# One pool of seven PSUM banks for all score and dense units of a fused attention and FFN block, and rearranged first and last stages

**Trace summary.** The page is one execution under the profiler, slowest core; times in us unless marked ns, Lnnn a source line. Parts: engine busy times, 40 slices in busy tenths (PEclk is TensorE's granted clock), DMA queues, the critical chain, the costliest instruction groups (busy, mean ns, idle before and its releaser), DMA issues.

```text
span 2166.8 us, 43669 instructions
## 1 busy us (share of the span) xinstructions
PE 2077.0 (96%) x17136; PEld 836.7 (39%) x17136; DVE 1696.8 (78%) x3094; ACT 1499.5 (69%) x2867; POOL 1008.6 (47%) x578
## 2 busy tenths in 40 slices
PE   4899999999999999999999999999999999999988
PEld 2123333344433434334343443434343343434345
DVE  7978998787887887878787887878878788877143
ACT  3299888766777667776777767776677766767532
POOL 2849269432866157472584427761475704300000
PEclk8689999999999999999999999999999999999999
DMA  5101200010010200111001200002001110000000
GB/s 179 33 9 37 82 19 26 26 67 21 16 34 20 89 16 9 35 58 49 16 25 26 83 25 17 28 16 96 11 17 36 31 57 16 16 9 28 1 1 39
DMA packets 40428, 76.87 MB, mean 35 GB/s; under 512 B 15024, under 2 KB 19488, under 8 KB 37280
## 3 DMA queue, kind: packets, MB, share of 16 engines
q1 hardware_dynamic: 35040, 51.02, 8.2%
q0 software_dynamic: 5184, 23.07, 2.8%
HBM read 46.27 MB, written 25.17 MB: 33 GB/s over the span
## 4 chain that ended last, share of the span: by engine, by line
PE 79%; DVE 13%; ACT 5%; issue 2%; DMA 0%; POOL 0%; SPq 0%; POOLq 0%; ACTq 0%; DVEq 0%
PE unit_banks L723 25%; PE unit_banks L587 21%; PE o_bank L632 19%; DVE maxima L987 8%; PE unit_banks L736 5%; PE unit_banks L659 4%; ACT probs L814 3%; PE unit_banks L597 2%; PE unit_banks L647 1%; DVE hT L1056 1%; DVE h0T L1059 1%; DVE stats L1133 1%; PE unit_banks L640 0%; ACT work L856 0%; ACT work L855 0%
## 5 line engine op out<-in xcount | busy, mean ns | idle before, releaser
L987 DVE TENSOR_REDUCE maxima<-unit_banks 128x1 f32<-128x512 f32 x2048 | 1307.4, 684 | 326.2 <-PE unit_banks L587 321.3
L814 ACT ACTIVATE probs<-unit_banks 128x512 f32<-128x512 f32 x2048 | 1118.7, 599 | 540.3 <-PE unit_banks L597 536.5
L587 PE MATMUL unit_banks<-k_stack,q_stack 48*128 48x512 f16 x2048 | 660.3, 392 | 26.0 <-DVE maxima L987 22.4
L597 PE MATMUL unit_banks<-q_stack,k_stack 50*128 50x512 f16 x2048 | 657.3, 387 | 6.3 <-ACT probs L814 4.2
L632 PE MATMUL o_bank<-probs,v_pair 128*32 128x256 f32 x8192 | 565.4, 388 | 0.5
L723 PE MATMUL unit_banks<-h0T,w 128*128 128x512 f16 x2048 | 480.1, 380 | 0.0
L1385 POOL TENSOR_TENSOR attn<-o_rows_sb,rden 128x256 f32<-128x256 f32 x63 | 39.2, 622 | 787.9 <-DVE rden L1000 774.3
L587 PEld LDWEIGHTS unit_banks<-k_stack,q_stack 48*128 48x128 f16 x2048 | 155.1, 94 | 525.9 <-DVE maxima L987 273.5
L632 PEld LDWEIGHTS o_bank<-probs,v_pair 128*32 128x32 f32 x8192 | 207.5, 109 | 297.0 <-issue 216.9
L723 PEld LDWEIGHTS unit_banks<-h0T,w 128*128 128x128 f16 x2048 | 189.4, 98 | 222.8 <-issue 33.1
L597 PEld LDWEIGHTS unit_banks<-q_stack,k_stack 50*128 50x128 f16 x2048 | 155.5, 93 | 46.3 <-ACT probs L814 37.0
(11 more groups left out here) (148 smaller groups left out, 1664.0 us busy)
## 6 DMA issues: line engine op xcount, KB each, us to landing
rows<-in_x POOLq DMA_DIRECT2D x8, 1024.0 KB, 5.9
q_stack<-q_scratch SPq DMA_DIRECT2D x128, 64.0 KB, 2.0
k_stack<-k_scratch SPq DMA_DIRECT2D x128, 64.0 KB, 2.0
work<-in_xT SPq DMA_DIRECT2D x7, 1024.0 KB, 6.9
q_scratch<-parts POOLq DMA_DIRECT2D x14, 512.0 KB, 3.3
k_scratch<-parts POOLq DMA_DIRECT2D x14, 512.0 KB, 3.2
out<-rows SPq DMA_DIRECT2D x7, 1024.0 KB, 4.9
q_stack<-q_scratch SPq DMA_DIRECT2D x128, 32.0 KB, 1.9
```

The source lines that it names most:

```text
L587: nc.tensor.matmul(units.out(unit), q_stack[row:row + STACK, r, t * P:(t + 1) * P], k_stack[row:row + STACK, r, half * 512:(half + 1) * 51 ...
L597: nc.tensor.matmul(units.out(unit), k_stack[row:end, r, kt * P:(kt + 1) * P], q_stack[row:end, r, half * 512:(half + 1) * 512], start=True ...
L814: nc.scalar.activation(probs[:, 2 * (kt % 2) + h, half * 512:(half + 1) * 512], units.out(unit), ACT.Exp, scale=exp_regs[2 * (n % PAIRS) + ...
L987: nc.vector.reduce_max(maxima[:, v // T % 2, h * T + t, half:half + 1], units.out(unit), AXIS_X)\
```

**Starting point.**

| what | value |
|---|---|
| time, median of 3 (lowest to highest) | 2164.18 us (2163.97 to 2168.8) |
| the profiled execution: its own time, its span | 2168.84 us, 2166.8 us |
| TensorE busy | 2077.0 us (96%) |
| VectorE busy | 1696.8 us (78%) |
| ScalarE busy | 1499.5 us (69%) |
| GpSimd busy | 1008.6 us (47%) |
| chain that ended last | PE 79%, DVE 13%, ACT 5%, issue 2% |
| granted TensorE clock, 0 to 60 us and 60 to 100 us | 0.82 and 0.55 |
| VectorE and TensorE busy from 200 to 340 us | 130.53 and 132.77 of 140 us |

**Reference program.**

```python
# x (8, 1024, 256), 16 heads of 16
def attention(x, w_qkv, b_qkv, w_lepe, b_lepe):
    qkv = (x @ w_qkv.T + b_qkv).reshape(b, n, 3, H, D).transpose(2, 0, 3, 1, 4)
    q, k, v = qkv[0], qkv[1], qkv[2]
    q, k = apply_rope(elu(q) + 1), apply_rope(elu(k) + 1)
    attn = softmax(einsum('bhnd,bhmd->bhnm', q, k) * scale)
    out = einsum('bhnm,bhmd->bhnd', attn, v)          # heads joined to 256 columns
    return out + depthwise_conv3(v, w_lepe) + b_lepe

def ffn(x, k0, k1, k2, s0, s1, s2):                   # dense(k, h) = h @ where(k, 1, -1)
    h = relu(s0 * dense(k0, concat([x, -x]))) * 2     # 256 -> 1024
    h = relu(s1 * dense(k1, h)) * 2                   # 1024 -> 1024
    return s2 * dense(k2, h)                          # 1024 -> 256

x = layernorm(x + attention(x, ...))
x = layernorm(x + ffn(x, ...))
```

**Modification.** The rings are gone. A program that runs when the kernel is built walks through the units in TensorE's order with an estimated duration of every write and read, and gives each unit the one of seven banks that by this estimate has been free longest; S, T and dense units all draw from these seven. Some dense units are dealt to other steps (the projections and some pieces of the FFN's middle layer to every second step), and the making of the FFN's weights on ScalarE is spread over chosen steps. At the start TensorE first makes 14 transposes, the load of x comes later, the K halves are stored from ScalarE's queue, the Q stacks are read back before the K ones, V is added and the first weights are made at other places of VectorE's order. At the end GpSimd adds seven eighths of the last attention output before the last pair is there, the layernorm is made in halves, and the second normalisation of the batch before comes later.

```diff
-START_OPS = (7, 8, 15, 16)
...
-WEIGHTS_AT = 8
+WEIGHTS_AT = tuple(s for s in range(10, BATCH) if s % T in (1, 4, 5, 6, 7) and not 22 <= s <= 26)[:2 * KF + KF // 2]
...
 def k_at(c):
-    return K_AT.get(c, 32)
+    return K_AT.get(c, 28)
+def spacing(c):
+    return 1 if c == 1 else 2
...
+WARM_UP = 14
...
-        deal(b + Q_AT, proj_units(c, 0))
+        for i, unit in enumerate(proj_units(c, 0)):
+            deal(b + Q_AT + spacing(c) * i, [unit])
         deal(b + scale_at(c, 0), [("scale", c, 0)])
-        deal(b + k_at(c), proj_units(c, 1))
+        for i, unit in enumerate(proj_units(c, 1)):
+            deal(b + k_at(c) + spacing(c) * i, [unit])
...
-            deal(b + 26, hidden_units("L1", m, 0, range(3)))
+            deal(b + 26, hidden_units("L1", m, 0, range(1)))
+            for i, piece in enumerate(piece for u in hidden_units("L1", m, 0, range(1, 3)) for piece in pieces_of(u)):
+                at[b + 29 + 2 * i].append(piece)
...
-            deal(b + 74, hidden_units("L1", m, 1, range(6, KF)))
+            for i, piece in enumerate(piece for u in hidden_units("L1", m, 1, range(6, KF)) for piece in pieces_of(u)):
+                at[b + 71 + 2 * i].append(piece)
...
-    rings = {"S": (0, 1, 4), "T": (2, 3), "": (5, 6, 4, 0, 1, 2, 3)}
     for u in START_UNITS:
-        yield u, rings[""], True, True
-    rings[""] = (5, 6)
+        yield u, True, True, True
     for v in range(T + LEAD):
         if v == T + 1:
-            yield ("max rows", 0), rings[""], True, True
+            yield ("max rows", 0), True, True, True
         for h in range(2):
             for half in range(2):
-                yield ("S", v, h, half), rings["S"], True, True
-    for s in range(STEPS):
-        if s == BATCH:
-            rings = {"S": (0, 1), "T": (2, 3), "": (4, 5, 6)}
+                yield ("S", v, h, half), True, True, True
+    for s in range(STEPS + 1):
         for h in range(2):
             for half in range(2):
                 if s + T + LEAD < STEPS:
-                    yield ("S", s + T + LEAD, h, half), rings["S"], True, True
-                yield ("T", s, 1 - h, half), rings["T"], True, True
+                    yield ("S", s + T + LEAD, h, half), True, True, True
+                if s < STEPS:
+                    yield ("T", s, 1 - h, half), True, True, True
             if h == 0:
-                for u in own_units(s):
-                    yield u, rings[""], True, True
-                for u, part in DEALT[s]:
-                    yield u, rings[""], part == 0, ends_unit((u, part))
-    rings = (4, 5, 6, 0, 1, 2, 3)
+                for u in done_behind(s - 1):
+                    yield u, False, False, True
+                for u in own_units(s) if s < STEPS else ():
+                    yield u, True, True, True
+                for u, part in DEALT.get(s, ()):
+                    ends = ends_unit((u, part))
+                    yield u, part == 0, ends, ends and u not in done_behind(s)
+            elif s > 0:
+                yield PV, False, False, False
     for u in [("O rows", NB * PAIRS - 1), *END_UNITS]:
-        yield u, rings, True, True
+        yield u, True, True, True
+PV = ("PV",)
+WRITING = {"S": 0.25, "T": 0.25, "PV": 0.9, "O rows": 0.15, "max rows": 0.15, "scale": 0.1, "bound": 0.1}
+DENSE_WRITING = 1.4
+READING = {"scores": 0.62, "scores_T": 0.48, "act": 0.65, "dve": 0.65}
...
-        full_count, free_count, turns, user, waited = {}, {}, {}, {}, {}
-        pending = {}
-        for u, ring, takes, ends in program_order():
-            first, last = READERS[u[0]]
+        full_count, free_count, user, waited = {}, {}, {}, {}
+        pending, taken, free_at, engine_at, now = {}, set(), {}, {}, 0.0
+        for u, takes, ends, read in program_order():
...
-            for i in range(4):
-                sp.wait_ge(start_split, START_OPS[i])
-                sp.dma_start((q_scratch, k_scratch)[i // 2].ap()[0, :, i % 2].rearrange("t p n -> p t n"),
-                             (parts[:], parts_b)[i % 2]).then_inc(start_written[i % 2], 16)
-                if i == 1:
-                    sp.dma_start(x_staged, xT[1]).then_inc(xT_loaded, 16)
+            for i, half in enumerate((parts[:], parts_b)):
+                sp.wait_ge(start_split, i + 1)
+                sp.dma_start(q_scratch.ap()[0, :, i].rearrange("t p n -> p t n"), half).then_inc(start_written[i], 16)
+            for i in range(2):
+                sp.wait_ge(start_written[i], 16)
+            load_q_stack(0)
+            sp.dma_start(x_staged, xT[1]).then_inc(xT_loaded, 16)
+            load_q_stack(1)
             for i in range(2):
                 sp.wait_ge(start_written[i], 2 * 16)
             sp.wait_ge(pool_setup, 6)
-            load_stacks(0)
-            load_stacks(1)
+            load_k_stack(0)
+            load_k_stack(1)
             load_edges(0)
             load_max(0)
-            load_stacks(2)
-            load_stacks(3)
+            for n in range(2, RING):
+                load_q_stack(n)
+                load_k_stack(n)
...
+            pe.wait_ge(pool_setup, 4)
+            for _ in range(WARM_UP):
+                nc.tensor.transpose(o_bank[:, 0:P], ident[:], ident[:])
...
+            def first_weights(kc):
+                if kc == 0:
+                    dve.wait_ge(k_loaded, 3 * 16)
+                then(nc.vector.tensor_tensor(w0[:, kc], k0_u8[:, kc], k0_u8[:, KC + kc], ALU.subtract))
+            weight_max()
+            dve.wait_ge(s_loaded, 3 * 16)
...
+            make_scale(("scale", 0, 0))
+            first_weights(0)
+            low_start(0, work[:])
+            dve.wait_ge(elu_done, 4)
+            rotate(nc.vector.tensor_tensor, work_of(0, 1), rotated)
+            make_scale(("scale", 0, 1))
+            first_weights(1)
+            low_start(1, work_of(0, 1))
+            for unit in v_units(0):
+                v_out(unit)
...
-            dve.wait_ge(lepe_done, NB * LEPE_OPS)
-            for half in range(2):
-                span = slice(tiles(half).start, tiles(half).stop)
-                nc.vector.tensor_tensor(r[:, span, :], attn[:, span, :], r[:, span, :], ALU.add).then_inc(sum_ready, 1)
-            for half in range(2):
-                dve.wait_ge(sum_ready, NB + half)
-                for t in tiles(half):
-                    ln_stats_of(m, 0, t)
-            ln_moments(m, 0)
-            for unit in LATE_UNITS:
-                dense(unit)
-            units.wait_read(dve, LATE_UNITS[-1])
-            dve.wait_ge(ln_scale[0], m + 1)
+            dve.wait_ge(sum_ready, NB)
+            cols = slice(C - C // PAIRS, C)
+            nc.vector.tensor_tensor(r[:, :, cols], attn[:, :, cols], r[:, :, cols], ALU.add).then_inc(sum_ready, 1)
+            dve.wait_ge(sum_ready, NB + 1)
+            for t in tiles(0):
+                ln_stats_of(m, 0, t)
+            ln_moments(m, 0, 0, T // 2)
+            for t in tiles(1)[:2]:
+                ln_stats_of(m, 0, t)
+            dense(LATE_UNITS[0])
+            for t in tiles(1)[2:]:
+                ln_stats_of(m, 0, t)
+            ln_moments(m, 0, T // 2, T)
+            dense(LATE_UNITS[1])
+            dve.wait_ge(ln_scale[0], m + 2)
             for t in tiles(1):
                 normalise(0, t)
-            for t in tiles(1):
-                ln_stats_of(m - 1, 1, t)
-            ln_moments(m - 1, 1)
+            dense(LATE_UNITS[2])
             for unit in END_UNITS[len(LATE_UNITS):]:
                 dense(unit)
+                if unit == ("L1", m, 0, 0):
+                    units.wait_read(dve, LATE_UNITS[-1])
+                    for t in tiles(1):
+                        ln_stats_of(m - 1, 1, t)
+                    ln_moments(m - 1, 1)
...
-            load_x(0)
...
+            load_x(0)
...
+            pool.wait_ge(attn_written, NB * PAIRS - 1)
+            seven = slice(0, C - C // PAIRS)
+            combine(rows_of(TAIL)[:, :, seven], attn[:, :, seven], rows_of(TAIL)[:, :, seven], ALU.add).then_inc(sum_ready, 1)
+            for half in range(2):
+                ln_scales(TAIL, 0, half * T // 2, (half + 1) * T // 2)
```

More of the change, by code:

```diff
@@ L90, in scale_at @@
 def scale_at(c, which):
-    return SCALE_AT[which].get(c, (14, 40)[which])
+    return SCALE_AT[which].get(c, (15, 40)[which])
 def pieces_of(unit):
@@ L116, in v_units @@
     return [("V", c, i) for i in range(4)]
-START_UNITS = [*proj_units(0, 0), *proj_units(0, 1), ("scale", 0, 0), *v_units(0)[:2], ("scale", 0, 1), *v_units(0)[2:],
+START_UNITS = [*proj_units(0, 0), *proj_units(0, 1), ("scale", 0, 0), ("scale", 0, 1), *v_units(0),
                ("bound", 0), ("bound", 1)]
 TAIL = NB - 1
+WARM_UP = 14
 LATE_UNITS = [("L1", TAIL - 1, 1, KF - 1), *out_units(TAIL - 1, 1)]
@@ L249, in __init__ @@
         self.hi = {}
-        full_count, free_count, turns, user, waited = {}, {}, {}, {}, {}
-        pending = {}
-        for u, ring, takes, ends in program_order():
-            first, last = READERS[u[0]]
```

(79 more changed lines are left out.)

**Outcome.** Change in run time: -3.2%.

| | before | changed |
|---|---|---|
| time, median (lowest to highest) | 2166.49 us (2163.97 to 2168.84), 4 runs | 2097.24 us (2094.53 to 2098.12), 4 runs |
| ratio, with its 95% interval | | 0.9678 [0.9661, 0.9696] |
| span of the profiled execution | 2166.8 us | 2092.4 us |
| TensorE, VectorE, ScalarE busy | 96%, 78%, 69% | 98%, 81%, 71% |
| chain that ended last | PE 79%, DVE 13%, ACT 5% | PE 86%, DVE 8%, ACT 3% |

A forecast was written before the change was run, and what follows sets the result against it. The prediction took TensorE's order, stopped by the two-bank ring of S scores, to bound the kernel from the second batch on. 2164 us less 50 (middle), 5 (start) and 6 (end) gave 2103 us, range 2062 to 2142 us.

The forecast's parts named there:

- TensorE's order bounds the kernel and the two-bank ring of the S scores stops it: From the second batch on: in 1040 us TensorE's weight loads for S stood 115.9 us behind VectorE's row maxima.
- The burst of low parts of hT among the row maxima shows the stop: VectorE takes the chain at 860.90 us, TensorE has it steadily again from 868.13 us; one pool lets S run on.
- What lacks is room between the engines: TensorE and VectorE wait for each other, 115.9 and 177.2 us in 1040 us; one pool of seven banks gives room.
- its way to a slower kernel (2191 us): Wrong estimated durations give S and T banks slow dense readers hold: 38 us, with 11 us from the ends; chance 0.06.
- The size of the middle, 50 us: Batches two to eight: 30 us won in 1040 us, 50 us over 56 eight-step groups of about 1767 us.
- a bit over a quarter of the S waits: Share of the 115.9 us counted as won; part is hidden behind matmuls, part returns as waits for other banks.
- The first batch gives nothing, since VectorE is busy 130.53 of 140 us: First batch: no gain was claimed, as VectorE is busy there for 130.53 of 140 us.
- 5 us at the start: Start: weight subtraction of 2.30 us moved into VectorE's wait for ScalarE, scale constants, V additions, earlier xT; 5 us in all.
- 6 us at the end: End: seven eighths of the 2.36 us addition leave the chain, normalisation and its statistics no longer delay; 6 us together.
- The sum: Whole kernel: 2164 - 50 - 5 - 6 = 2103 us; faster by over 0.3% has a chance of 0.88.

**Why the prediction was right, and where its terms were off.**

The forecast was 2103 us in a range of 2062 to 2142 us, and the change took the kernel from 2166.49 to 2097.24 us, a ratio of 0.9678 [0.9661, 0.9696]. **The main cause is the choice of PSUM banks**: each unit takes, of the seven banks, the one that has been free longest by an estimate made when the kernel is built. With the new start and end and the old dealing of units, three separate rings took 2150.42 us and this pool 2103.47 us, which is 46.9 of the 69.3 us; with the new dealing the two took 2169.95 and 2097.24 us. Nothing else gives as much: the new start and end alone are worth about 17 us (2150.42 against 2167.37 us, the median of the kernel before beside those runs), and the new dealing on top of pool and ends 6.2 us.

**Step by step.**

- *"TensorE's order bounds the kernel and the two-bank ring of the S scores stops it": right.* From 600 to 1640 us the weight loads of S waited 115.9 us for VectorE's row maxima before and 65.5 us after, their longest wait fell from 1.1 to 0.5 us, and a batch of 64 steps went from 254.7 to 248.8 us. The changed kernel's chain has 86% on TensorE and 8% on VectorE, where it was 79% and 13%.
- *"The burst of low parts of hT among the row maxima shows the stop": cured, and smaller than it was read.* (A low part is the rest that VectorE makes when a value is split into two halves of 16 bits; hT is the input of the FFN.) VectorE held the chain there for 7.2 us before and holds it for 7.1 us after. TensorE stood for 1.4 us of them before and for 0.3 us after. The eight steps around the burst gained 2.2 us, the rest of the batch 3.7 us. So the chain had left TensorE while it mostly still worked. Over 1040 us it was idle for 16.7 us before, 7.9 us of them behind row maxima, and 6.5 us while transposes waited for normalised rows, which the prediction did not name; after, it was idle for 3.6 us. In a batch that is 3.2 of the 5.9 us; the other 2.7 us lie in time that the profile counts as busy, and no row divides them.
- *"What lacks is room between the engines": only a part of it.* With the new dealing in all three, three rings took 2169.95 us, the same seven banks shared by all but taken in a fixed turn 2151.12 us, and the changed kernel 2097.24 us. So sharing gave 18.8 us and the choice of the bank the other 53.9 us. In the fixed turn, score tiles were given banks that dense units' readers had not left: of 1040 us TensorE stood for 5.9 us behind ScalarE's reads of projections and for 8.8 us behind VectorE's low parts. The prediction put this down as its way to a slower kernel (2191 us), and tied it to wrong durations in the estimate. That condition was wrong: with flat durations, 0.5 us a write and 0.6 us a read, the kernel took 2099.05 us. An estimate that follows the order of the reads was enough here; how long they take need not be known well.
- *The size of the middle, 50 us: over by 8 us, and near by luck.* Batches two to eight gave 41.9 us between the traces. The forecast took a bit over a quarter of the S waits, 30 us in 1040 us; the batches show 5.9 in 254.7 us, which is 24 us in 1040 us. Nothing gave the quarter, and of the 115.9 us only 7.9 us were time in which TensorE stood.
- *"The first batch gives nothing, since VectorE is busy 130.53 of 140 us": wrong.* It gave 16.5 us (173.9 to 157.4 us), 14.0 us of them before the stretch from 200 to 340 us that was read for it. From 117 to 174 us VectorE was busy for 42.81 of 57 us only, ScalarE, with 20 FFN weight pieces in a row, for 52.52 us and TensorE for 54.41 us, at a granted clock of 0.88, where the changed kernel has 1.00 from 109 to 178 us. Single traces divide the 16.5 us. With the new start and end alone the batch takes 170.1 us, with the pool too 165.3 us, and with the new dealing too 157.4 us. So 4.8 us belong to the pool and up to 7.9 us to spreading those weights (apart from a scale unit one step later). The first 3.8 us came with nothing changed in the batch itself. They go with the clock: the 16 steps that took 56.9 us at 0.88 took 53.1 us at 0.94 and then 1.00. Whether the new start or that one execution changed the clock is not shown.
- *"5 us at the start": undersized, it was 8.4 us.* The rotation on VectorE began at 17.02 us and not at 21.79 us. xT had been on the chain until 9.43 us, beside the load of x that now comes later; it was there by 6.8 us. Without the 14 transposes at the head the rotation began at 19.47 us. From the rotation to the first row maximum it took 34.3 us where it had taken 38.4 us, as the scale constants were made before it and the weight subtraction (2.30 us in one piece) in ScalarE's time. The transposes are not needed for the total: without them the kernel took 2096.79 us.
- *"6 us at the end": 7.6 us.* From the last copy of the O bank to the first matmul of the last FFN 14.5 us passed, where it had been 20.2 us, since neither the 2.36 us addition nor the normalisation holds TensorE any more. The rest lies in that FFN's first units, whose chain segment went from 43.29 to 41.60 us.
- *The sum: nearer than its terms.* Forecast were 61 us, between the traces there were 74.4 us and between the medians 69.3 us. The middle was put 8.1 us too high, the start and the end together 5.0 us and the first batch 16.5 us too low, and these errors cancel in part.

**What the dealing is.** With rings, the new dealing costs 19.5 us (2169.95 against 2150.42 us). Of 1040 us TensorE was idle for 26.4 us with it and for 14.8 us with the dealing of before, and 11.0 us of the 26.4 us are projections and hidden units that wait for one of the three dense banks behind VectorE's low parts. At one place ScalarE, with a projection and normalisations close together, held the chain for 6 us, but TensorE stood for only 0.3 us of them. With the pool the new dealing gives 6.2 us. A schedule made for one buffer scheme was no measure of the other. Why the spread pieces of the middle FFN layer in particular were chosen was not tried apart from the projections.

The Trainium skill's page "Perfetto Trace Analysis", section "Matmuls", says that independent matmul groups should rotate through different PSUM banks, so that the evacuation of one overlaps the next group's matmuls. This case agrees in part: with the same dealing, a plain rotation through seven shared banks took 2151.12 us, and rotations through two, two and three took 2169.95 us. But which bank comes next mattered more, as the groups are read by different engines at unequal distances behind them: the order in which banks come free, followed in the choice, brought the kernel to 2097.24 us.

**What to carry to other kernels.**

Where one engine writes in a fixed order and several others read at their own pace, share the buffers among all uses, and let a program choose for each use the buffer whose last reader comes first; with the same schedule, a ring for each use took 2170 us, one common ring 2151 us and the chosen buffers 2097 us. The estimate behind the choice may be crude: flat durations took 1.8 us more. Redo the schedule with such a change, and judge the two together, since the same dealing cost 19.5 us under rings and gave 6.2 us under the pool.

**What the runs showed of the hardware that was not expected.**

- The sum of waits was a poor guide. From 600 to 1640 us TensorE's weight loads waited for VectorE and ScalarE, over all the lines that the view gives, 125 us before, 89 us with the change, 129 us with the flat durations and 169 us with the fixed turn. The batches took 254.7, 248.8, 249.3 and 256.3 us. So the flat durations wait as long in sum as the kernel before and are nearly as fast as the changed one. TensorE's idle time in the same stretch was the better guide: 16.7, 3.6, 5.4 and 20.7 us for these four, and 26.4 us with rings and the new dealing, where a batch took 257.1 to 258.8 us. Most of a weight load's wait is hidden behind matmuls still running: before, 115.9 us of waits for row maxima left TensorE idle for 7.9 us.
- The granted clock of the first batch was not tied to its order. From 117 to 174 us it was 0.88 before, a mean between the two levels of 1.2 and 2.4 GHz. With ScalarE's weights in the same row, but the new start, it was 0.97 with rings and 0.99 with the pool, and with the weights spread it was 1.00, with rings (2169.95 us in all) as with the pool. The two groups of eight steps at 0.88 took 3.8 us more than the same instructions at 0.94 and 1.00. What lowered the clock was not separated.
- The 14 transposes at the head brought the higher clock forward, as the weight loads of the first projections were 0.43 us apart and not 0.85 us, but the chain then waited for the small broadcast rows, which landed at 17.0 us. The rotation does not read them: it waits for one semaphore that counts them together with its cosines and sines, and these had landed by 13.0 us (the sines, issued at 5.27 us, took 7.7 us). What the start would gain from a semaphore of their own was not tried.
